# First modulation weights in two column halves with wk between them, and k's first products on two chunks of h

## Chip, cores and metric

One core of one Trainium2 chip runs the whole kernel. The metric is the time of one execution in device microseconds (us); lower is better. The kernel before takes 190.18 us, the median of three runs (190.03, 190.18, 190.53).

## What is computed

A transformer block with adaptive layer norm, for x of 1024 tokens by 512 columns, all in float32. Cut to what matters:

```python
mod = (silu(c) @ wmod).reshape(1, 6, 1, -1)      # wmod is 512 x 3072
sa, ca, ga, sb, cb, gb = (mod[:, i] for i in range(6))
ga, gb = floor_of_magnitude(ga, 0.25), floor_of_magnitude(gb, 0.25)
h = layernorm(x) * (1 + ca) + sa
x = x + ga * attention(h, wq, bq, wk, bk, wv, bv)   # 32 heads of 16; each token attends over its heads
h = layernorm(x) * (1 + cb) + sb
x = x + gb * ffn(h, gate, kernel, bias, lora_A, lora_B, lora_A_shared, lora_B_shared)
```

The change lies in the first 25 us or so: the layer norm of the first half of the tokens, the modulation by `sa` and `ca`, and the product of h with wk.

## The kernel before

The program is written out by hand: each engine has its own list of instructions, and semaphores order them across engines. Tokens are handled in two halves of 512 (k = 0, 1). The 512 columns are four chunks of 128 (IC = 4). A projection has four outputs o of 128 rows, each a sum over the four chunks c of h; a part (o, c) is three TensorE products (`split_product`, L1024 to L1026: high by low, low by high, high by high), since each operand is kept as a rounded high part and a low rest. A weight comes in natural rows, is transposed by TensorE (`transposes`, L1016) into PSUM, and is taken out in two steps, high (a copy) and low (a subtraction). For wk, VectorE does both (L789, L792). PSUM has eight banks, and `bank_plan` hands them out in the order of its list; a stage that takes a bank waits until the stage that had it eight places before has been emptied.

SyncE issues all loads from one queue in program order: the vector c, four row tiles of x, `wm_attn` (the columns 0 to 1023 of wmod, that is sa and ca, L336) in four row chunks of 512 KB, wk in four chunks (L338), wq in four (L341), the other four tiles of x, two of the four chunks of the rest of wmod (`wm_sum`, `wm_next`, L347), then the biases of k, q and v as nine small loads into `b_col` (L352, L355; one 4-byte element to a partition for k and q), the gate, and the last chunks of wmod and wv.

sa and ca as columns: VectorE adds the four row chunks of `wm_attn`, each weighted by silu(c) (L809, L819; the last chunk in two column halves), TensorE sums over the partitions by products with a column of ones (L1059, `mod_attn` 0 and 1), and VectorE puts the sums into `modc` (L829, L830). ScalarE makes h from the transposed, normalised x (`h_t`, L547) and its high part (L554), GpSimd its low part (L447, `h_split`). TensorE transposes x (`h_t(0)`), runs ten filler products (`WARM // 3`, L1052), waits for the two modulation sums, transposes wk, and then computes k for the first half of the tokens, chunk by chunk over all four outputs.

What follows k: TensorE transposes wq and the second half of x (`h_t(1)`), whose four PSUM banks are those that the four outputs of k held. ScalarE empties these (L562), adding the bias, and its list for this stage is

```python
act.wait_ge(wm_rest_in[0], 16)
nc.scalar.activation(wm_sum, wm_sum, ACT.Copy, scale=silu[:, 2 * IC:2 * IC + 1]).then_inc(wm_begun, 1)
act.wait_ge(b_col_in, 16 * (2 * IC + 1))
project("k", 0, k_n, 0)
project("k", 1, k_n, 0)
take_hi("wq_t", 0, wq_hi)
project("k", 2, k_n, 0)
take_hi("wq_t", 1, wq_hi)
project("k", 3, k_n, 0)
```

Only behind the last transposes of `h_t(1)` come the products of q for the first half.

Of the kernel before, what the change touches and what calls it, by code (L numbers as in the profile page):

```python
# [4 lines left out]
F32 = mybir.dt.float32  # L5
F32R = mybir.dt.float32r
ALU = mybir.AluOpType
# [18 lines left out]
def bank_plan(NB, IC, NSH, NCT):  # L26


    def half(k, n):
        return range(k * n, (k + 1) * n)  # L30

    uses = [("h_t", i, "a") for i in half(0, IC)]
    uses += [("mod_attn", i, "v") for i in range(2)]
    uses += [("wk_t", i, "v") for i in range(IC)]
    uses += [("k", i, "a") for i in half(0, IC)]
# [30 lines left out]
def adaln_block(nc, x, wq, bq, wk, bk, wv, bv, gate, kern, bias, lora_a, lora_b, lora_as, lora_bs, cond, wmod, out):  # L66
# [37 lines left out]
    with ExitStack() as ctx:  # L104
# [91 lines left out]
        xn2 = xn2_r.rearrange("p (j n) -> p j n", j=NBH)  # L196
        wm_attn = chunked(wm_attn_r)
        wk_nat, wq_nat, wv_nat = chunked(wk_nat_r), chunked(wq_nat_r), chunked(wv_nat_r)
        sign_tmp = wm_next[0][:, 0:hid]
# [38 lines left out]
        cond_in = sem("cond_in")  # L238
        wm_attn_in = [sem(f"wm_attn_in{c}") for c in range(IC)]
        wm_rest_in = [sem(f"wm_rest_in{c}") for c in range(IC)]  # L240
# [73 lines left out]
        def emptied(stage, i):  # L314
# [3 lines left out]
            return (dve_emptied if who == "v" else act_emptied), sum(1 for w in uses[:u + 1] if w[2] == who)  # L318

        block = ctx.enter_context(nc.Block())  # L320

        @block.sync
        def _(sp):
# [198 lines left out]
        def _(act):  # L522
# [56 lines left out]
            for n, j in enumerate(XN_ACT):  # L579
                nc.scalar.activation(xn[0][:, j, :], xn[0][:, j, :], ACT.Identity, bias=shift[:, n:n + 1],  # L580
                                     scale=rstd[:, j:j + 1]).then_inc(xn_by_act, 1)
            act.wait_ge(*emptied("mod_attn", 0))
# [161 lines left out]
        def _(dve):  # L744
# [39 lines left out]

            def take_wk(o):
                dve.wait_ge(psum_written, written("wk_t", o))
                src = bank("wk_t", o).rearrange("p (i n) -> p i n", i=IC)
                hi, lo = (t.rearrange("p (i o n) -> p o i n", i=IC, o=IC)[:, o] for t in (wk_hi, wk_lo))
                nc.vector.tensor_copy(hi, src).then_inc(w_hi_made, 1)  # L789
                weights_taken[0] += 1  # L790
                dve.wait_ge(w_hi_made, weights_taken[0])
                nc.vector.tensor_tensor(lo, src, hi.bitcast(F32), ALU.subtract).then_inc(dve_emptied, 1)  # L792

            def take_lo(stage, i, hi, lo):
# [12 lines left out]
                                           op0=ALU.mult, op1=ALU.mult).then_inc(shift_ready, 1)  # L807
            dve.wait_ge(wm_attn_in[0], 16)
            link(nc.vector.tensor_scalar(wm_attn[:, 0], wm_attn[:, 0], silu[:, 2 * IC:2 * IC + 1], None, ALU.mult))  # L809
            nc.vector.tensor_scalar(xn[0][:, 0, :], xn[0][:, 0, :], mv_v[:, 0, 0:1], rstd[:, 0:1],  # L810
                                    ALU.subtract, ALU.mult).then_inc(xn_ready, 1)
            for c in range(1, IC):
                dve.wait_ge(wm_attn_in[c], 16)

                for i in range(1 if c + 1 < IC else 2):
                    total, chunk = wm_attn[:, 0], wm_attn[:, c]
                    if c + 1 == IC:
                        total, chunk = (t.rearrange("p (u i n) -> p u i n", u=2, i=2)[:, :, i] for t in (total, chunk))
                    ins = nc.vector.scalar_tensor_tensor(out=total, in0=chunk,  # L819
                                                         scalar=silu[:, 2 * IC + c:2 * IC + c + 1], in1=total,  # L820
                                                         op0=ALU.mult, op1=ALU.add)
# [5 lines left out]
            for i in range(2):  # L827
# [5 lines left out]
            for o in range(IC):  # L833
                take_wk(o)
            layer_norm_stats(NBH, NB, xn, x_in)
# [164 lines left out]
        def _(pe):  # L1000
# [37 lines left out]

            def h_t(k):
                for i in range(IC):  # L1040
                    transposes("h_t", k * IC + i, [xn[k][:, j, i * P:(i + 1) * P] for j in range(NBH)])

            pe.wait_ge(ones_made, 1)

            for n in range(WARM):
                nc.tensor.matmul(bank("wk_t", 1)[:, 0:P], ones[:], ones[:], start=True, stop=True)
            pe.wait_ge(ident_made, 1)
            pe.wait_ge(xn_ready, NBH - len(XN_ACT))
            pe.wait_ge(xn_by_act, len(XN_ACT))
            h_t(0)  # L1050
            for n in range(WARM // 3):
                nc.tensor.matmul(bank("wk_t", 1)[:, 0:P], ones[:], ones[:], start=True, stop=True)  # L1052
            for i in range(2):

# [6 lines left out]
                ins.then_inc(psum_written, 1)  # L1061
            for o in range(IC):
# [3 lines left out]
            for c in range(IC):  # L1066
                pe.wait_ge(h_split, c + 1)
                for o in range(IC):
                    if c == 0:
                        pe.wait_ge(*emptied("wk_t", o))  # L1070
                    ins = project_part(take("k", o) if c == 0 else bank("k", o), 0, o, c, wk_hi, wk_lo)
                    if c == IC - 1:
                        ins.then_inc(psum_written, 1)
# [3 lines left out]
            h_t(1)  # L1077
            for i in range(IC):
# [162 lines left out]
```

## Time and profile before

| | |
|---|---|
| runs | 190.18 us median (190.03 to 190.53) |
| profiled execution | 191.63 us, of which the span of the trace is 189.8 us |
| TensorE busy | 180.8 us (95%) |
| VectorE, ScalarE, GpSimd busy | 120.4, 104.5, 87.4 us |
| moved by DMA | 27.95 MB, mean 147 GB/s |
| mean granted clock of TensorE | 0.99 |

The span starts before the first instruction's work, and all positions below are microseconds from its start. PE is TensorE, DVE VectorE, ACT ScalarE, POOL GpSimd; SPq is the queue of SyncE, which issues the DMAs. A row of the timeline merges neighbouring instructions of one line: start, duration, line, operation, tiles, count, and in brackets how long the engine had been idle before and what ended that. The busy share counts overlapping instructions once. The granted clock is 1.00 for 2.4 GHz and 0.50 for 1.2 GHz.

### The profile page before, as it was taken

To read this page: it belongs to the slowest core of one execution; us is meant where nothing else is said; L and a number is where in the kernel's file an instruction comes from. 1 tells how busy PE (TensorE), PEld (TensorE's weight loads), DVE (VectorE), ACT (ScalarE), POOL (GpSimd) and SP (SyncE) were. 2 spreads that over 40 slices of the span, in tenths; PEclk is the share of its full clock that TensorE was granted. 3 is DMA by queue.
4 is the path that set the end of the run, shared out by engine and by line. 5 is a ranking of instruction groups with operands and counts; after the bars stand their busy time and mean duration, and the time that the engine had idled before them with its cause. 6 is when DMAs were issued, how large, how long until landed. Compare 5 with 4: busy or idle time off the path is not lost.

```text
span 189.8 us, 3335 instructions
## 1 busy us (share of the span) xinstructions
PE 180.8 (95%) x1326; PEld 154.6 (81%) x1326; DVE 120.4 (63%) x193; ACT 104.5 (55%) x177; POOL 87.4 (46%) x59
## 2 busy tenths in 40 slices
PE   6997999799999999999999999999999899999993
PEld 6997778688778898888799879964989688888892
DVE  4674994792193277972026977579948587955543
ACT  8623914995124688354366486795674445444410
POOL 1000797099600297984007994945199042420000
PEclk9999699999999999999999999999999999999999
DMA  4999998968197059599859937969690001111112
GB/s 125 372 299 271 301 388 262 409 157 106 45 129 102 3 96 122 78 164 134 89 96 130 297 146 232 185 132 264 176 122 4 0 2 55 55 60 55 61 68 94
DMA packets 24848, 27.95 MB, mean 147 GB/s; under 512 B 12000, under 2 KB 16480, under 8 KB 24192
## 3 DMA queue, kind: packets, MB, share of 16 engines
q1 hardware_dynamic: 24832, 27.74, 63.1%
q8 instruction: 10, 0.16, 0.4%
q14 instruction: 6, 0.05, 0.1%
HBM read 17.24 MB, written 2.10 MB: 102 GB/s over the span
## 4 chain that ended last, share of the span: by engine, by line
PE 76%; DVE 10%; DMA 6%; POOL 3%; SPq 2%; issue 2%; ACT 2%; DVEq 0%
PE ps L1024 15%; PE ps L1026 15%; PE ps L1025 15%; PE ps L1108 8%; PE ps L1016 7%; DMA wm_attn<-in_L_wmod_dram 6%; PE ps L1205 4%; PE ps L1122 4%; PE ps L1161 3%; POOL ctx_c L491 3%; DVE xres L943 2%; DVE xn L779 1%; DVE wk_lo L792 1%; DVE wk_hi L789 1%; DVE stats L768 1%
## 5 line engine op out<-in xcount | busy, mean ns | idle before, releaser
L452 POOL MEMSET diag<- 128x2048 f32 x8 | 14.4, 1823 | 20.8 <-PE ps L1016 20.7
L477 POOL TENSOR_TENSOR steps<-steps,rmax 128x1024 f32<-128x1024 f32 x8 | 15.3, 1925 | 12.0 <-DVE rmax L889 12.0
L447 POOL TENSOR_TENSOR hT_lo<-h_full,hT_hi 128x512 fp32r<-128x512 f32 x8 | 12.1, 1528 | 18.5 <-ACT hT_hi L554 18.5
L698 ACT ACTIVATE h_full<-ps,modc 128x128 f32<-128x128 f32 x32 | 12.1, 456 | 13.3 <-PE ps L1016 13.3
L519 POOL TENSOR_TENSOR xres<-xres,bias_bc 128x512 f32<-128x512 f32 x8 | 12.3, 1563 | 13.0 <-DVE xn L779 13.0
L484 POOL TENSOR_TENSOR steps<-steps,rinv 128x1024 f32<-128x1024 f32 x8 | 15.3, 1918 | 3.8 <-DVE rinv L899 3.8
L889 DVE TENSOR_REDUCE rmax<-steps 128x32 f32<-128x1024 f32 x8 | 9.6, 1199 | 11.8 <-ACT steps L525 11.8
L562 ACT ACTIVATE k<-ps,b_col 128x512 f32<-128x512 f32 x8 | 9.3, 1184 | 12.6 <-PE ps L1026 10.2
L1108 PEld LDWEIGHTS ps<-diag,q 128*64 128x64 f32 x256 | 14.6, 192 | 1.2 <-issue 1.2
L1108 PE MATMUL ps<-diag,q 128*64 128x128 f32 x256 | 14.9, 277 | 0.6 <-issue 0.6
L1122 PEld LDWEIGHTS ps<-diag,steps 128*64 128x64 f32 x256 | 13.9, 137 | 1.1 <-issue 1.1
L1122 PE MATMUL ps<-diag,steps 128*64 128x128 f32 x256 | 14.4, 273 | 0.0
L628 ACT ACTIVATE steps<-steps 128x1024 f32<-128x1024 f32 x8 | 8.5, 1066 | 10.0 <-POOL steps L477 10.0
L1024 PE MATMUL ps<-kern_lo,h_hi 128*128 128x512 f32 (+1 forms) x36 | 14.0, 388 | 0.0
L1024 PE MATMUL ps<-hT_lo,wk_hi 128*128 128x512 f32 x32 | 13.6, 426 | 0.4 <-DVE wk_lo L792 0.4
L491 POOL TENSOR_TENSOR ctx_c<-ctx_c,ga_col 128x512 f32<-128x512 f32 x8 | 10.0, 1282 | 8.4 <-DVE ctx_c L913 8.4
L1026 PE MATMUL ps<-kern_hi,h_hi 128*128 128x512 f32 (+1 forms) x36 | 13.3, 370 | 0.0
L1025 PE MATMUL ps<-kern_hi,h_lo 128*128 128x512 f32 (+1 forms) x36 | 13.2, 366 | 0.0
L895 DVE TENSOR_REDUCE rsum<-steps 128x32 f32<-128x1024 f32 x8 | 9.7, 1216 | 5.3 <-ACT steps L628 5.3
L568 ACT ACTIVATE v<-ps,b_col 128x512 f32<-128x512 f32 x8 | 9.3, 1187 | 6.7 <-PE ps L1026 6.6
L1026 PE MATMUL ps<-hT_hi,wk_hi 128*128 128x512 f32 x32 | 12.7, 398 | 0.0
L1025 PE MATMUL ps<-hT_hi,wk_lo 128*128 128x512 f32 x32 | 12.7, 397 | 0.0
(140 smaller groups left out, 460.0 us busy)
## 6 DMA issues: line engine op xcount, KB each, us to landing
wm_next<-in_L_wmod_dram SPq DMA_DIRECT2D x3, 1024.0 KB, 8.9
x<-_attn_hidden_states_dram SPq DMA_DIRECT2D x8, 256.0 KB, 8.3
wm_attn<-in_L_wmod_dram SPq DMA_DIRECT2D x4, 512.0 KB, 7.7
diag<-k SPq DMA_DIRECT2D x16, 128.0 KB, 4.7
q<-q SPq DMA_DIRECT2D x16, 128.0 KB, 4.9
diag<-v SPq DMA_DIRECT2D x8, 256.0 KB, 7.3
xres<-_attn_hidden_states_dram SPq DMA_DIRECT2D x2, 1024.0 KB, 10.0
out_dram<-xres SPq DMA_DIRECT2D x7, 256.0 KB, 2.0
```

The source lines that it names most:

```text
L447: nc.gpsimd.tensor_tensor(hT_lo[k][:, c], h_full[:, c], hT_hi[k][:, c].bitcast(F32), ALU.subtract).then_inc(h_split, 1)
L452: nc.gpsimd.memset(diag_s[k][:, s, :], 0.0).then_inc(diag_zero, 1)
L477: nc.gpsimd.tensor_tensor(rows, rows, rmax[:, c % 2 * RCH:(c % 2 + 1) * RCH].unsqueeze(2).to_broadcast([P, RCH, H]), ALU.subtract).then_in ...
L484: nc.gpsimd.tensor_tensor(rows, rows, rinv[:, c % 2 * RCH:(c % 2 + 1) * RCH].unsqueeze(2).to_broadcast([P, RCH, H]), ALU.mult).then_inc(no ...
L491: nc.gpsimd.tensor_tensor(part, part, ga_col[:].unsqueeze(1).unsqueeze(1).to_broadcast([P, QUAD, n * GB, D]), ALU.mult).then_inc(ctx_gated, 1)
L519: nc.gpsimd.tensor_tensor(x_j, x_j, bias_bc[:], ALU.add).then_inc(biased, 1)
L1016: ins = nc.tensor.transpose(dst[0:m, n * k:(n + 1) * k], src, ident[0:k, 0:k])
L1024: nc.tensor.matmul(dst, a_hi, b_lo, start=start, stop=False)
L1025: nc.tensor.matmul(dst, a_lo, b_hi, start=False, stop=False)
L1026: return nc.tensor.matmul(dst, a_hi, b_hi, start=False, stop=stop)
L1108: ins = nc.tensor.matmul(dst[r, n * P:(n + 1) * P].rearrange("p (e c) -> p e c", c=IC), q2_g[:, g], diag_k[k][:, g], start=True, stop=True)
L1122: ins = nc.tensor.matmul(to[r, n], pT_g[k][:, g, r], diag_v[k][:, g, 2 * y:2 * y + 2], start=True, stop=True)
```

## The change

`wm_attn` is loaded as eight DMAs of 256 KB: first the four row chunks of column half 0 (columns 0 to 255 of sa and of ca), then three chunks of wk, then the four row chunks of half 1, then the last chunk of wk. A half takes two runs of 256 columns (1 KB each) from each row, where one run of 1024 columns (4 KB) was taken. VectorE sums each half by itself. TensorE's order becomes: modulation half 0, two chunks of h, wk 0 and 1, the other two chunks of h transposed, wk 2, k's parts (0,0), (1,0), (2,0), wk 3, and modulation half 1 among k's parts with chunk 1. The filler products behind `h_t(0)` are left out. ScalarE takes over the high parts of wk 2 and 3.

```diff
-    uses = [("h_t", i, "a") for i in half(0, IC)]
-    uses += [("mod_attn", i, "v") for i in range(2)]
-    uses += [("wk_t", i, "v") for i in range(IC)]
+    uses = [("mod_attn", 0, "v"), ("h_t", 0, "a"), ("h_t", 1, "a"), ("wk_t", 0, "v"), ("wk_t", 1, "v")]
+    uses += [("h_t", 2, "a"), ("h_t", 3, "a"), ("wk_t", 2, "v"), ("wk_t", 3, "v"), ("mod_attn", 1, "v")]
...
-            for c in range(IC):
-                sp.dma_start(wm_attn[:, c, :], wm[:, c, 0:2 * hid]).then_inc(wm_attn_in[c], 16)
-            for c in range(IC):
+            def load_wm_attn(i):
+                for c in range(IC):
+                    sp.dma_start(wm_attn_i[:, c, :, i], wm[:, c, 0:2 * hid].rearrange("p (u i n) -> p u i n", u=2, i=2)[:, :, i]
+                                 ).then_inc(wm_attn_in[i * IC + c], 16)
+            def load_wk(c):
                 sp.dma_start(wk_nat[:, c, :],
                              wk.rearrange("(h c d) n -> c d h n", c=IC, d=D)[c]).then_inc(wk_in[c], 16)
+            load_wm_attn(0)
+            for c in range(IC - 1):
+                load_wk(c)
+            load_wm_attn(1)
+            load_wk(IC - 1)
...
             act.wait_ge(*emptied("mod_attn", 0))
-            h_t(0)
-            h_high_part(0)
-            h_t(1)
+            for i in range(2):
+                h_t(i)
+                h_high_part(i)
+            for o in range(2, IC):
+                wk_high_part(o)
             act.wait_ge(*emptied("mod_attn", 1))
             for i in range(2, IC):
                 h_t(i)
-            for i in range(1, IC):
                 h_high_part(i)
...
+            sum_modulation(0, [0])
+            nc.vector.tensor_scalar(xn[0][:, 0, :], xn[0][:, 0, :], mv_v[:, 0, 0:1], rstd[:, 0:1],
+                                    ALU.subtract, ALU.mult).then_inc(xn_ready, 1)
+            sum_modulation(0, range(1, IC))
+            take_modulation(0)
+            for o in range(2):
+                dve.wait_ge(psum_written, written("wk_t", o))
+                link(nc.vector.tensor_copy(wk_parts(o)[0], bank("wk_t", o).rearrange("p (i n) -> p i n", i=IC)))
+                wk_low_part(o)
+            sum_modulation(1, range(2))
+            weights_taken[0] += 1
+            dve.wait_ge(w_hi_made, weights_taken[0])
+            wk_low_part(2)
+            sum_modulation(1, range(2, IC))
+            weights_taken[0] += 1
+            dve.wait_ge(w_hi_made, weights_taken[0])
+            wk_low_part(3)
+            take_modulation(1)
             layer_norm_stats(NBH, NB, xn, x_in)
...
-            h_t(0)
-            for n in range(WARM // 3):
-                nc.tensor.matmul(bank("wk_t", 1)[:, 0:P], ones[:], ones[:], start=True, stop=True)
...
+            modulation(0)
+            pe.wait_ge(xn_ready, NBH - len(XN_ACT))
+            pe.wait_ge(xn_by_act, len(XN_ACT))
+            h_t(0, range(2))
+            wk_t(0)
+            wk_t(1)
+            h_t(0, range(2, IC))
+            wk_t(2)
+            for o in range(IC - 1):
+                k_part(o, 0)
+            wk_t(IC - 1)
+            k_part(0, 1)
+            modulation(1)
+            k_part(1, 1)
+            k_part(2, 1)
+            k_part(IC - 1, 0)
+            k_part(IC - 1, 1)
+            for c in range(2, IC):
+                for o in range(IC):
+                    k_part(o, c)
```

The lines left out before `modulation(0)` are the old order: both modulation sums, the four chunks of wk, then k chunk by chunk over all four outputs. `wk_high_part(o)` and `wk_low_part(o)` are the two halves of the old `take_wk(o)`.

## Rows read from the trace of the kernel before

**Rows 1.** The page: busy time, share of the span and instructions of TensorE.
```profile
PE 180.8 (95%) x1326; PEld 154.6 (81%) x1326; DVE 120.4 (63%) x193; ACT 104.5 (55%) x177; POOL 87.4 (46%) x59
```

**Rows 2.** Waits of TensorE in the span: us in total, times, longest.
```profile
PE ps L1016 <- ACT k L562: 1.1, 2, 0.8
...
PE ps L1205 <- ACT a_cat L718: 0.7, 1, 0.7
PE ps L1108 <- issue: 0.6, 1, 0.6
PE ps L1024 <- DVE wk_lo L792: 0.4, 1, 0.4
```

**Rows 3.** Timeline of TensorE, 16 to 38 us.
```profile
16.07 1.95 PE L1059 MATMUL ps<-ones,wm_attn 128*128 128x1 f32 x16 [1.09 <-DVE wm_attn L819]
...
20.41 0.78 PE L1024 MATMUL ps<-hT_lo,wk_hi 128*128 128x512 f32 x1
...
32.97 1.91 PE L1016 MATMUL ps<-ident,wq_nat 128*128 128x128 f32 x16
...
36.03 0.66 PE L1016 MATMUL ps<-ident,x 128*128 128x128 f32 x4 [0.28 <-ACT k L562]
37.51 0.66 PE L1016 MATMUL ps<-ident,x 128*128 128x128 f32 x4 [0.82 <-ACT k L562]
37.92 0.47 PE L1024 MATMUL ps<-hT_lo,wq_hi 128*128 128x512 f32 x1
```

**Rows 4.** Timeline of ScalarE, 27 to 38 us.
```profile
27.88 2.01 ACT L594 ACTIVATE wm_sum<-wm_sum,silu 128x2048 f32<-128x2048 f32 x1 [0.81 <-DMA wm_sum<-in_L_wmod_dram]
32.27 2.19 ACT L562 ACTIVATE k<-ps,b_col 128x512 f32<-128x512 f32 x2 [2.39 <-DMA b_col<-in_L_attn_bv_dram]
34.24 0.65 ACT L538 ACTIVATE wq_hi<-ps 128x512 fp32r<-128x512 f32 x1
...
36.30 1.16 ACT L562 ACTIVATE k<-ps,b_col 128x512 f32<-128x512 f32 x1
```

**Rows 5.** The last bias load (L355): issue in ns with its start, and us from there to landing.
```profile
L355 SPq DMA_DIRECT2D b_col<-in_L_attn_bv_dram x1: 2157/2157/2157, 25.1 to 25.1; - x1
...
DMA to landing us min/median/max: 7.2/7.2/7.2
```

**Rows 6.** DMA queue in five stretches (5-5.6, 10-11, 14-20, 25-27, 41-43 us): packets, MB, share.
```profile
q1 hardware_dynamic: 132, 0.24, 104.2%
...
q1 hardware_dynamic: 116, 0.43, 104.6%
...
q1 hardware_dynamic: 863, 1.57, 105.4%
...
q1 hardware_dynamic: 119, 0.86, 103.4%
...
q1 hardware_dynamic: 385, 0.36, 83.4%
```

**Rows 7.** Stretches: busy us of PE, PEld, DVE, ACT, POOL; granted clock, DMA share, GB/s.
```profile
6.00:8.00 2.00, 2.00 (x21) 2.00 (x20) 1.64 (x6) 0.88 (x2) 0.00 (x0) 1.00 0.92 352
...
18.00:20.00 2.00, 2.00 (x15) 1.83 (x14) 1.64 (x5) 1.97 (x4) 1.05 (x1) 0.69 1.07 260
20.00:22.00 2.00, 2.00 (x8) 1.71 (x7) 1.93 (x4) 2.00 (x5) 0.76 (x2) 0.50 1.06 257
...
33.00:38.00 5.00, 3.90 (x34) 3.42 (x32) 3.78 (x5) 5.00 (x8) 0.00 (x0) 1.00 1.00 416
```

**Rows 8.** Timeline of VectorE, 12 to 24 us.
```profile
12.66 1.28 DVE L819 SCALAR_TENSOR_TENSOR wm_attn<-wm_attn,silu 128x1024 f32<-128x1024 f32 x1 [0.74 <-DMA wm_attn<-in_L_wmod_dram]
15.27 1.41 DVE L819 SCALAR_TENSOR_TENSOR wm_attn<-wm_attn,silu 128x512 f32<-128x512 f32 x2 [1.32 <-DMA wm_attn<-in_L_wmod_dram]
...
23.24 0.69 DVE L792 TENSOR_TENSOR wk_lo<-ps,wk_hi 128x512 fp32r<-128x512 f32 x1
```

**Rows 9.** Timeline of SyncE's queue, 3 to 20 us.
```profile
3.19 1.87 SPq L336 DMA_DIRECT2D wm_attn<-in_L_wmod_dram  x4
5.11 2.87 SPq L338 DMA_DIRECT2D wk_nat<-in_L_attn_wk_dram  x4
...
15.01 4.26 SPq L352 DMA_DIRECT2D b_col<-in_L_attn_bk_dram  x4
```

More of the change, by code:

```diff
@@ L197, in adaln_block @@
         wm_attn = chunked(wm_attn_r)
+        wm_attn_i = wm_attn_r.rearrange("p (c u i n) -> p c u i n", c=IC, u=2, i=2)
         wk_nat, wq_nat, wv_nat = chunked(wk_nat_r), chunked(wq_nat_r), chunked(wv_nat_r)
@@ L238, in adaln_block @@
         cond_in = sem("cond_in")
-        wm_attn_in = [sem(f"wm_attn_in{c}") for c in range(IC)]
+        wm_attn_in = [sem(f"wm_attn_in{c}") for c in range(2 * IC)]
         wm_rest_in = [sem(f"wm_rest_in{c}") for c in range(IC)]
@@ L318, in emptied, with wk_parts @@
             return (dve_emptied if who == "v" else act_emptied), sum(1 for w in uses[:u + 1] if w[2] == who)
+        def wk_parts(o):
+            return [t.rearrange("p (i o n) -> p o i n", i=IC, o=IC)[:, o] for t in (wk_hi, wk_lo)]
         block = ctx.enter_context(nc.Block())
@@ L581, in _, with wk_high_part @@
                                      scale=rstd[:, j:j + 1]).then_inc(xn_by_act, 1)
+            def wk_high_part(o):
+                act.wait_ge(psum_written, written("wk_t", o))
+                nc.scalar.activation(wk_parts(o)[0], bank("wk_t", o).rearrange("p (i n) -> p i n", i=IC),
+                                     ACT.Copy).then_inc(w_hi_made, 1)
             act.wait_ge(*emptied("mod_attn", 0))
-            h_t(0)
-            h_high_part(0)
-            h_t(1)
+            for i in range(2):
[3 more added lines that the diff above has]
+                wk_high_part(o)
             act.wait_ge(*emptied("mod_attn", 1))
@@ L783, in _, with wk_low_part @@
             weights_taken = [0]
[L785 to L792, printed above, removed]
+            def wk_low_part(o):
+                hi, lo = wk_parts(o)
+                nc.vector.tensor_tensor(lo, bank("wk_t", o).rearrange("p (i n) -> p i n", i=IC), hi.bitcast(F32),
+                                        ALU.subtract).then_inc(dve_emptied, 1)
             def take_lo(stage, i, hi, lo):
@@ L807, in _, with sum_modulation @@
                                            op0=ALU.mult, op1=ALU.mult).then_inc(shift_ready, 1)
[L808 to L821, printed above, removed]
+            def sum_modulation(i, chunks):
+                for c in chunks:
+                    dve.wait_ge(wm_attn_in[i * IC + c], 16)
+                    total, weight = wm_attn_i[:, 0, :, i], silu[:, 2 * IC + c:2 * IC + c + 1]
+                    if c == 0:
+                        ins = nc.vector.scalar_tensor_tensor(out=total, in0=total, scalar=weight, op0=ALU.mult,
+                                                             in1=ones[:, 0:1].unsqueeze(1).to_broadcast([P, 2, hid // 2]),
+                                                             op1=ALU.mult)
+                    else:
+                        ins = nc.vector.scalar_tensor_tensor(out=total, in0=wm_attn_i[:, c, :, i], scalar=weight, in1=total,
+                                                             op0=ALU.mult, op1=ALU.add)
                     if c + 1 < IC:
@@ L825, in _, with take_modulation @@
                         ins.then_inc(mod_summed, 1)
-            for i in range(2):
+            sum_modulation(0, [0])
+            nc.vector.tensor_scalar(xn[0][:, 0, :], xn[0][:, 0, :], mv_v[:, 0, 0:1], rstd[:, 0:1],
+                                    ALU.subtract, ALU.mult).then_inc(xn_ready, 1)
+            sum_modulation(0, range(1, IC))
+            def take_modulation(i):
                 dve.wait_ge(psum_written, written("mod_attn", i))
@@ L831, in _ @@
                                         ALU.add).then_inc(dve_emptied, 1)
-            for o in range(IC):
-                take_wk(o)
+            take_modulation(0)
[12 more added lines that the diff above has]
+            take_modulation(1)
             layer_norm_stats(NBH, NB, xn, x_in)
@@ L1037, in project, with h_t, modulation @@
                 ins.then_inc(psum_written, 1)
-            def h_t(k):
-                for i in range(IC):
+            def h_t(k, chunks):
+                for i in chunks:
                     transposes("h_t", k * IC + i, [xn[k][:, j, i * P:(i + 1) * P] for j in range(NBH)])
-            pe.wait_ge(ones_made, 1)
-            for n in range(WARM):
-                nc.tensor.matmul(bank("wk_t", 1)[:, 0:P], ones[:], ones[:], start=True, stop=True)
-            pe.wait_ge(ident_made, 1)
-            pe.wait_ge(xn_ready, NBH - len(XN_ACT))
-            pe.wait_ge(xn_by_act, len(XN_ACT))
-            h_t(0)
-            for n in range(WARM // 3):
-                nc.tensor.matmul(bank("wk_t", 1)[:, 0:P], ones[:], ones[:], start=True, stop=True)
-            for i in range(2):
+            def modulation(i):
                 pe.wait_ge(mod_summed, i + 1)
@@ L1061, in _, with wk_t, k_part @@
                 ins.then_inc(psum_written, 1)
-            for o in range(IC):
+            def wk_t(o):
                 pe.wait_ge(wk_in[o], 16)
                 transposes("wk_t", o, [wk_nat[:, o, i * P:(i + 1) * P] for i in range(IC)])
-            for c in range(IC):
+            def k_part(o, c):
                 pe.wait_ge(h_split, c + 1)
-                for o in range(IC):
[L1069 to L1073, printed above, removed]
+                if c == 0:
+                    pe.wait_ge(*emptied("wk_t", o))
+                ins = project_part(take("k", o) if c == 0 else bank("k", o), 0, o, c, wk_hi, wk_lo)
+                if c == IC - 1:
+                    ins.then_inc(psum_written, 1)
+            pe.wait_ge(ones_made, 1)
+            for n in range(WARM):
+                nc.tensor.matmul(bank("wk_t", 1)[:, 0:P], ones[:], ones[:], start=True, stop=True)
+            pe.wait_ge(ident_made, 1)
+            modulation(0)
[16 more added lines that the diff above has]
+            for c in range(2, IC):
+                for o in range(IC):
+                    k_part(o, c)
             pe.wait_ge(wq_in, 16 * IC)
@@ L1076, in _ @@
             pe.wait_ge(xn_ready, XN_DVE)
-            h_t(1)
+            h_t(1, range(IC))
             for i in range(IC):
```

## The prediction, made before the changed kernel was built or timed

> **What bounds the kernel now.** I read the page first. TensorE is busy for 180.8 of 189.8 us [rows 1], so a saving at the start is worth its full length only if TensorE has nothing else to wait for behind it. TensorE's waits give the places [rows 2]: from 38 us to the end there are only two, 0.7 and 0.6 us, so a delay or a gain of q's first product (37.92 us) [rows 3] passes to the end nearly one for one. The question is what decides when that product starts.
>
> The timeline of TensorE around the change shows the modulation sums at 16.07 us behind VectorE, and k's first product at 20.41 us [rows 3]; wk's last low part ends at 23.93 us, which stalls the first pass of k by 0.4 us [rows 8, 2]. These are what the edit moves. Then I followed k's consumer. TensorE leaves k at 32.97 us, transposes wq and x, and waits twice, 0.28 and 0.82 us, both times for ScalarE's emptying of k [rows 3]. ScalarE's timeline explains this: its first k (L562) starts at 32.27 us, after 2.39 us of idleness that ended with a DMA, the last of the bias loads [rows 4]. From there ScalarE has no gap until the fourth output of k ends at 37.46 us (36.30 + 1.16), and TensorE's last four transposes follow at 37.51 us and q at 37.92 us [rows 4, 3]. So q's start is the landing of `b_col` (32.27) plus 5.65 us, and the landing is confirmed from the other side: the bias load of v was issued at 25.1 us and took 7.2 us [rows 5]. k's first output was complete some 2 us before TensorE left k at 32.97 us (nine more products at 0.23 us), so before ScalarE could use it. The stage that the change speeds up is therefore not what ends last; the DMA queue is.
>
> **The early part of the change.** Half 0 of the modulation weights is 1 MB. The third and fourth chunks of `wm_attn` started their sums at 12.66 and 15.27 us [rows 8], with 1.5 and 2 MB of it loaded; with 1 MB to go instead of 2 the sum can be complete some 2 us after 10.6, so near 12.6 instead of the first half's 16.0. Half the sixteen one-column products of 1.95 us take 1.0 us [rows 3], h's chunk needs ScalarE and GpSimd (some 0.8, 0.6 and 1.3 us), and I put k's first part at 16.5 to 17.5 us, 3 to 4 us earlier. The rest of k is held by half 1, which I expect at 18 to 19 us, and wk 3 behind it: VectorE sums the last chunk (0.7 us), takes wk 3 (0.7 us) and half 1 (0.3 us), and then h chunks 2 and 3 come through ScalarE and GpSimd by 25 to 26 us. TensorE has k's parts with chunks 0 and 1 (24 products) to do meanwhile, and then 24 products at 0.23 us, 5.5 us. k ends at 30.5 to 31.5 us, not 33.1: some 2 us earlier. That is an estimate from those rows, and it need not be sharp: what k gains, TensorE then waits for `b_col`. wq's transposes (1.9 us) end near 33, and k's first bank is free no earlier than 32.27 + 1.1 us. Removing the filler products costs nothing, as they filled a wait for VectorE. VectorE gains work (one more 0.7 us sum pass, less the two high parts of wk, 1.4 us, that ScalarE takes over), all ahead of its statistics on the second half of x, which wait for x in any case. GpSimd keeps its four low parts. Gain of all this on the path: 0.
>
> **The DMA queue.** This is the term that I count. Bytes are the same, all in the one queue ahead of the biases. What changes is the run: 512 packets of 4 KB become 2048 of 1 KB. The price of a packet comes from stretches in which one size dominates [rows 6]: time is share x 16 engines x length, number is bytes by size.
> - 2 KB (x, 5 to 5.6 us): 1.042 x 16 x 0.6 = 10.0 us for 0.24 MB, 117 packets: 85 ns.
> - 4 KB (`wm_attn`, 10 to 11 us): 16.7 us for 0.43 MB, 105 packets: 159 ns.
> - 8 KB (rest of wmod, 25 to 27 us): 33.1 us for 0.86 MB, 105 packets: 315 ns.
> - 2 KB of wk and wq (14 to 20 us): 101 us for 1.57 MB, 767 packets: 132 ns; these gather rows across the heads.
> - 1 KB (k to the diagonal, on-chip, 41 to 43 us): 26.7 us for 0.36 MB, 351 packets: 76 ns.
>
> The first two give 74 ns for 2 KB and 11 ns to each packet, so a 1 KB packet costs 48 ns. Four of them are 192 against 159 ns, 33 ns more for each of 512 rows, over 16 engines 1.06 us. The 4 and 8 KB packets leave only 3 ns of fixed cost: 3 x 3 ns x 32 = 0.3 us, the lower bound. The upper: half of wk's packet, 66 ns, gives (264 - 159) x 32 = 3.4 us; the on-chip 76 ns gives 4.6 us. The rows nearest to the new loads are x and `wm_attn` themselves, plain rows onto 128 partitions, so I take 0.9 us, a little under the fit as its two stretches are short.
>
> The Trainium skill (DMA: Bandwidth & Descriptors, section Why small descriptors are slow) puts it as about three cycles of overhead to a packet beside one cycle per 32 bytes. By that, 1 KB costs 35 cycles and 4 KB 131, so four small ones are 7% dearer, and 2 MB at 5.1 us (512 x 159 ns / 16) would cost 0.35 us more instead of 0.9; an estimate from that page. The rows' own fit between 2 and 4 KB says more, that between 4 and 8 KB about the page's.
>
> SyncE also issues four more DMAs, at 0.47 us each (1.87 us for four) [rows 9], perhaps 0.7 with two runs to a row as wk's took (2.87 us for four). Everything behind `wm_attn` is issued 2 to 3 us later. That is hidden: wk was issued at 5 us while the queue had work to 15 us and more, and the bias issues, which stretched over 15 to 27 us with 0.6 to 2.3 us apiece, are held back by the full queue and not by SyncE: the last took 2.16 us to issue [rows 5]. If this cover were missing, the whole 2 us would go onto `b_col`.
>
> So `b_col` lands near 33.2 us, q starts near 38.8 us, and the sum is 0 + 0.9 us. Against the profiled execution that is 189.8 + 0.9 = 190.7 us of span and 191.63 + 0.9 = 192.5 us in all; the runs' median lies 1.45 us below the profiled execution, so I forecast 191.1 us.
>
> **Rivals.**
> 1. The forecast: `b_col` later by 0.6 to 1.4 us, and nothing else; 191.1 us (190.8 to 191.6). Chance 0.40.
> 2. The wait costs the clock as well. Between 33 and 38 us TensorE was busy 3.90 of 5 us at full clock [rows 7]. With k done 2 us earlier and `b_col` 0.9 us later, it has only the four groups of transposes, 0.66 us each, from 33 to 38.8 us. After the one-column products and their wait, at 18 to 22 us, the clock was 0.69 and then 0.50 (1.2 GHz): 0.31 x 2 + 0.50 x 2 = 1.6 us of full-speed work lost [rows 7]. The same over q's first products gives 191.1 + 1.6 = 192.7, or less if part of it falls on the waits. Against it: 3.90 us of busy time did keep the clock, and no row shows where it gives way. Chance 0.20. [...]
> 3. The small packets cost next to nothing (the 4 and 8 KB fit, 0.3 us): no measurable change, 190.5 us. Measurable is 0.3% or 0.57 us. Chance 0.22.
> 4. They cost as much as wk's gathered packets do: 190.2 + 3.4 = 193.6 us. Chance 0.05.
> 5. Faster. From 6 to 8 us, as `wm_attn` begins, the DMA share falls to 0.92 where the neighbours reach 1.0 or more [rows 7]: 0.08 x 2 x 16 = 2.6 us of engine time. If it falls on two of the sixteen engines, they run 1.3 us behind for the rest, and a load counts as landed when its last engine is done. Smaller loads with wk between could close that gap. `b_col` would then land at 33.2 - 1.3 = 31.9 us, and the time is 189.8 us; it is measurably faster only once the gap closed exceeds 0.9 + 0.6 = 1.5 us, or if the packets are cheap as in 3: 190.18 + 0.3 - 1.3 = 189.2 us. Nothing shows that the order of the loads made the gap. Chance 0.13.
>
> A case in which k itself is late is covered: it may end as late as before, 33.1 us, without a price. It would need half 1 some 2 us later than I put it.
>
> **Numbers.** Slower is 1, 2, 4 and a little less than all of them for their soft edges: 0.62. Same is 3 and those edges: 0.25. Faster is 5: 0.13. The range runs from 189.7 (most of 5) to 192.9 us (most of 2); what lies outside is 4 and the far parts of 2 and 5.
>
> **What would show it.** k's first product at 16.5 to 17.5 and last at 30.5 to 31.5 us; ScalarE's first L562 still ended by a DMA of `b_col`, at 33.2 us, with more idle time before it; TensorE idle for some 2 us before `h_t(1)`; q's first product 5.65 us behind the landing; the mean 1 KB packet at 48 ns; the clock 1.00 from 33 to 45 us, else rival 2. The prediction is wrong if L562 starts with the end of k instead of with `b_col`, or if `b_col` lands by 32.3 us.

## The result, and the profile after

The changed kernel takes 192.04 us, the median of four runs (190.91, 192.02, 192.06, 193.76), against 190.24 us for the kernel before in the same comparison: ratio 1.0089, 95% interval 1.0049 to 1.0129. Slower, by more than the 0.9 us forecast. Measured again beside the experiments, in twelve runs, it is 190.65 us (189.98 to 192.20) against 190.18: ratio 1.0024, interval 1.0000 to 1.0048. The size therefore depends on which executions one catches, and a part of this document is about why. Ratios leave out executions more than 1.5% above the fastest of the same kernel (192.12 us of e4_after_bias, 193.55 us of e5_order and 193.07 us of the kernel before); medians hold them. The profiled execution took 192.02 us with a span of 190.2 us, 0.4 us over that of before.

TensorE's busy time and the slices of its clock, from the page of the changed kernel (the first answers to [rows 1]):

```profile
PE 180.8 (95%) x1306; PEld 154.6 (81%) x1306; DVE 120.7 (63%) x194; ACT 105.9 (56%) x179; POOL 87.5 (46%) x59
...
PEclk9999669999999999999999999999999999999999
```

The same work, and two slices at 0.6. The profile of before, from which the prediction was read, has one such slice and a mean clock of 0.990; of 105 further executions of that kernel one is as low (0.991), and all others have 0.997 or more. The timeline of TensorE, which answers to [rows 3]:

```profile
11.95 1.02 PE L1079 MATMUL ps<-ones,wm_attn 128*128 128x1 f32 x8 [0.41 <-DVE wm_attn L833]
...
16.43 0.50 PE L1054 MATMUL ps<-hT_lo,wk_hi 128*128 128x512 f32 x1 [0.34 <-POOL hT_lo L461]
...
19.87 0.47 PE L1054 MATMUL ps<-hT_lo,wk_hi 128*128 128x512 f32 x1 [1.71 <-issue]
...
22.88 1.70 PE L1079 MATMUL ps<-ones,wm_attn 128*128 128x1 f32 x8
...
34.08 1.91 PE L1046 MATMUL ps<-ident,wq_nat 128*128 128x128 f32 x16
...
37.97 0.66 PE L1046 MATMUL ps<-ident,x 128*128 128x128 f32 x4 [0.68 <-ACT k L576]
38.38 0.47 PE L1054 MATMUL ps<-hT_lo,wq_hi 128*128 128x512 f32 x1
```

k's first product comes 4 us earlier (16.43 against 20.41 us). Then TensorE stands still for 1.71 us ahead of part (2,0), and k ends 1.1 us later than before (34.08 against 32.97). VectorE's timeline says what it stood still for:

```profile
16.43 0.69 DVE L807 TENSOR_TENSOR wk_lo<-ps,wk_hi 128x512 fp32r<-128x512 f32 x1
17.04 1.22 DVE L829 SCALAR_TENSOR_TENSOR wm_attn<-wm_attn,silu,ones 128x512 f32<-128x512 f32 x1
18.29 0.75 DVE L833 SCALAR_TENSOR_TENSOR wm_attn<-wm_attn,silu 128x512 f32<-128x512 f32 x1
19.08 0.69 DVE L807 TENSOR_TENSOR wk_lo<-ps,wk_hi 128x512 fp32r<-128x512 f32 x1
```

The low part of wk 2 (19.08 us) stands in VectorE's list behind the first two passes over half 1. TensorE's 1.71 us are labelled "issue", but they end at 19.87 us, just behind this row's end (19.77 us), and part (2,0) waits for it by the program: the label hides a wait. The stretches of the changed kernel (columns as in [rows 7]):

```profile
18.00:20.00 2.00, 0.29 (x2) 0.16 (x2) 1.93 (x4) 0.00 (x0) 0.00 (x0) 1.00 1.06 269
20.00:22.00 2.00, 2.00 (x8) 1.65 (x9) 1.18 (x2) 0.17 (x1) 0.00 (x0) 0.63 1.05 323
22.00:24.00 2.00, 2.00 (x9) 1.78 (x8) 0.69 (x1) 0.43 (x1) 0.00 (x0) 0.50 1.10 430
24.00:26.00 2.00, 2.00 (x7) 1.71 (x8) 1.39 (x5) 1.09 (x2) 0.00 (x0) 0.50 1.01 418
26.00:28.00 2.00, 2.00 (x8) 1.59 (x7) 1.60 (x7) 1.97 (x4) 1.55 (x2) 0.66 1.00 354
```

Behind the idle stretch the clock falls to 1.2 GHz and stays there to 27.4 us (from 20.5 us, by these shares). The full-speed work lost is 2 x (0.37 + 0.50 + 0.50 + 0.34) = 3.4 us, twice the 1.6 us that the kernel before lost in its profile [rows 7]. ScalarE's first emptying of k, the row that answers to [rows 4]:

```profile
32.29 2.19 ACT L576 ACTIVATE k<-ps,b_col 128x512 f32<-128x512 f32 x2 [1.61 <-PE ps L1056]
```

It was ended by k's product, not by the bias load, and the bias load of v (which answers to [rows 5]) had landed at 25.4 + 5.7 = 31.1 us, 1.2 us earlier than before:

```profile
L369 SPq DMA_DIRECT2D b_col<-in_L_attn_bv_dram x1: 908/908/908, 25.4 to 25.4; - x1
...
DMA to landing us min/median/max: 5.7/5.7/5.7
```

Both are what the prediction named as signs of its being wrong. The change was slower, as forecast, but in this execution by another way. The profile doesn't stand for all four: 192.06 us came at a clock of 0.999, so the clock does not explain that one, and no trace of it was kept.

### The profile page after: what moved, and what is told of

It reads as the page before. It is cut to its first block, busy times and chain, and to the rows that moved or that the text cites. A ratio compares the mean times of both kernels' runs of the same rounds, so it can differ in the third digit from the quotient of the medians.

```text
span 190.2 us, 3306 instructions
## 1 busy us (share of the span) xinstructions
PE 180.8 (95%) x1306; PEld 154.6 (81%) x1306; DVE 120.7 (63%) x194; ACT 105.9 (56%) x179; POOL 87.5 (46%) x59
## 4 chain that ended last, share of the span: by engine, by line
PE 78%; DVE 9%; POOL 3%; ACT 3%; issue 3%; DMA 2%; SPq 1%; ACTq 0%
PE ps L1054 16%; PE ps L1056 16%; PE ps L1055 16%; PE ps L1155 8%; PE ps L1046 6%; PE ps L1252 4%; PE ps L1169 4%; PE ps L1208 3%; POOL ctx_c L505 3%; DVE stats L788 2%; DMA x<-_attn_hidden_states_dram 2%; DVE xres L973 2%; DVE xn L799 1%; PE ps L1079 1%; ACT k L576 1%
## 5 line engine op out<-in xcount | busy, mean ns | idle before, releaser
L1054 PE MATMUL ps<-hT_lo,wk_hi 128*128 128x512 f32 x32 | 14.3, 446 | 2.1 <-issue 1.7
L1056 PE MATMUL ps<-hT_hi,wk_hi 128*128 128x512 f32 x32 | 13.4, 418 | 0.0
L1055 PE MATMUL ps<-hT_hi,wk_lo 128*128 128x512 f32 x32 | 13.2, 412 | 0.0
```

The lines of the kernel that those rows point to most:

```text
L1054: nc.tensor.matmul(dst, a_hi, b_lo, start=start, stop=False)
L1055: nc.tensor.matmul(dst, a_lo, b_hi, start=False, stop=False)
L1056: return nc.tensor.matmul(dst, a_hi, b_hi, start=False, stop=stop)
```

## The experiments

Each was compared with the kernel before on the same chip, but not all on one chip. The numbers of all are together in this table; positions are of each run's one profiled execution, whose time is given too, as some are far from their median. "Low clock" counts the executions whose mean granted clock was 0.991 or less; all others have 0.997 or more. The kernel before has 105 executions, in the three comparisons and in b0_before, with 1 such (1 of 47 on chip 5, 0 of 58 on chip 2).

| run | chip | median us | ratio (95%) | low clock | profiled us | k ends | biases land | q starts |
|---|---|---|---|---|---|---|---|---|
| b0_before | 5 | 190.40 | 1.0004 (0.9983-1.0025) | 0 of 12 | 191.03 | 33.21 | 31.92 | 37.62 |
| e0_after | 2 | 190.65 | 1.0024 (1.0000-1.0048) | 1 of 12 | 190.27 | 31.74 | 31.17 | 36.85 |
| e1_split | 2 | 190.44 | 1.0012 (0.9989-1.0035) | 0 of 12 | 190.76 | 32.61 | 31.58 | 37.23 |
| e2_fill | 2 | 190.37 | 1.0020 (0.9998-1.0042) | 0 of 12 | 190.38 | 31.45 | 31.20 | 36.90 |
| e3_bias | 2 | 190.22 | 0.9997 (0.9978-1.0016) | 0 of 12 | 189.68 | 31.72 | 26.50 | 36.02 |
| e4_after_bias | 5 | 189.89 | 0.9985 (0.9959-1.0011) | 5 of 12 | 191.44 | 33.57 | 26.48 | 37.92 |
| e5_order | 5 | 191.23 | 1.0046 (1.0017-1.0076) | 6 of 12 | 193.55 | 30.37 | 31.75 | 37.72 |
| e6_order_bias | 5 | 189.41 | 0.9968 (0.9945-0.9991) | 2 of 12 | 189.75 | 31.72 | 27.06 | 36.33 |
| e7_order_fill | 2 | 190.67 | 1.0026 (1.0008-1.0044) | 0 of 12 | 190.54 | 30.16 | 31.27 | 37.06 |
| e8_runs512 | 2 | 191.73 | 1.0106 (1.0063-1.0150) | 3 of 6 | 193.99 | 32.03 | 33.27 | 39.12 |
| e9_bias_late | 2 | 197.00 | 1.0342 (1.0293-1.0392) | 4 of 4 | 197.60 | 31.97 | 35.92 | 41.85 |
| e10_best | 2 | 189.29 | 0.9961 (0.9941-0.9982) | 0 of 12 | 188.84 | 30.61 | 28.85 | 35.41 |

**The two kernels again.** The kernel before against itself:

> The kernel before against itself: a second profile of it and the spread of the comparison. In the profile read for the prediction the clock was at 1.2 GHz for 3.4 us and the bias loads landed at 32.27 us; the profiled execution was 1.4 us above the median. Theory C (near-equal limits): in an execution at full clock k ends near 31.8 us, as in the run with the early bias loads (31.72), q starts at 36 to 37 us, and the span is 188 to 188.7 us. Ratio 1.000 within 0.002.

The span was 189.2 us, so the theory's 188.7 was not met in this execution, at full clock all the time: its modulation sums came as late as in the first profile (the one-column products at 16.29 us), and k ended at 33.2 us. From q's start to the end of the span, it took 151.6 us, and 151.9, 151.8 and 151.65 us in the profiles of before, after and e0_after. All of the difference between these executions lies ahead of q, and a span can be turned into q's start: a median execution of before, 190.2 us and so 188.4 us of span, starts q near 36.6 us. Both profiles of the kernel before are later than its median.

The changed kernel again:

> The changed kernel once more, for its spread and a second profile. Theory A (the clock): k's products run at 1.2 GHz for some 7 us (20.9 to 27.8 us in the first profile), k ends at 34.1 us, and the end of k, not the bias load, sets q's start: expected about 1.0 to 2 us slower than before, with the slow stretch of the clock longer than before's 3.4 us. Theory B (the loads): the bias loads land later than 32.3 us in most executions, and the first profile, where they landed at 31.1 us, was a lucky one: expected a landing at 33 us or later and ScalarE's first k ended by that DMA.

Theory A fits three of sixteen executions of the changed kernel (192.20, 192.02 and 193.76 us at a clock of 0.991, 0.982, 0.991); the other thirteen, the unexplained 192.06 us among them, have a mean of 190.63 us against 190.21 for the 104 of before, 0.4 us more. In the profile of this run TensorE stood still at the same place for as long as in the first, and yet the clock never fell:

```profile
20.10 0.47 PE L1054 MATMUL ps<-hT_lo,wk_hi 128*128 128x512 f32 x1 [1.72 <-issue]
```

So this wait alone doesn't decide it. k ended at 31.74 us, and ScalarE waited for the biases as predicted:

```profile
31.16 2.23 ACT L576 ACTIVATE k<-ps,b_col 128x512 f32<-128x512 f32 x2 [2.11 <-DMA b_col<-in_L_attn_bv_dram]
```

q followed at 36.85 us, 5.69 us behind the landing (5.65 forecast).

**The split loads alone.**

```diff
             for c in range(IC):
-                sp.dma_start(wm_attn[:, c, :], wm[:, c, 0:2 * hid]).then_inc(wm_attn_in[c], 16)
+                for i in range(2):
+                    sp.dma_start(wm_attn_i[:, c, :, i], wm[:, c, 0:2 * hid].rearrange("p (u i n) -> p u i n", u=2, i=2)[:, :, i]
+                                 ).then_inc(wm_attn_in[c], 16)
...
```

> The kernel before with one edit: each of the four row chunks of the modulation weights is loaded as two column halves (1 KB runs), in the old order, with everything else as before. Theory B (small packets delay the queue): 0.4 to 1.2 us slower, with the bias loads landing at 33 us. Theory A (the loads are not what costs): no change within 0.3 us, or a little faster if, as in the first profile of the change, no DMA engine lags and the bias loads land near 31.1 us.

No difference that the comparison can tell (1.0012, interval across 1), and the biases landed at 31.58 us, so neither expectation is excluded in full; Theory B's 33 us is. The last bias load shows what the queue's bytes don't. Its issue by SyncE, in b0_before and then here:

```profile
L355 SPq DMA_DIRECT2D b_col<-in_L_attn_bv_dram x1: 2152/2152/2152, 24.8 to 24.8; - x1
```
```profile
L358 SPq DMA_DIRECT2D b_col<-in_L_attn_bv_dram x1: 901/901/901, 25.7 to 25.7; - x1
```

It is issued later here, as longer work ahead of it would have it, but the issue itself takes 0.90 us and not 2.15, and so ends 0.4 us earlier. In all nine profiles with these loads in their old place, the two of before among them, the landing follows the end of this issue by 4.7 to 5.0 us.

**Runs of 512 bytes.** The same with `u=4`, that is four runs to a row:

> As e1_split, but each load takes four runs of 128 columns (512 bytes) to a row: 4096 packets for the modulation weights in place of 512 (before) or 2048 (e1_split). By the prediction's fit of the packet price (11 ns to a packet) the biases land 1.4 us later than in e1_split, near 33.0 us, and the kernel is 1.2 to 2 us slower than before. If a packet costs only 3 ns beyond its bytes, as the 4 and 8 KB packets gave: 0.4 us later than e1_split and less than 0.7 us slower than before.

1.7 us slower, landing 1.7 us behind e1_split's, ScalarE's first k ended by it (33.33 us). This is the direct evidence that shorter runs delay the queue and that, once late enough, the queue sets the end. Two reservations: three of the six executions lost clock (the other three have a median of 191.53 us), and the profiled one, 193.99 us, is the slowest of the six, so its landing may be later than most. The queue's totals from 8 to 10 us, one run after the other: e8_runs512, then e1_split, then b0_before.

```profile
q1 hardware_dynamic: 1172, 0.58, 120.5%
```
```profile
q1 hardware_dynamic: 738, 0.71, 110.4%
```
```profile
q1 hardware_dynamic: 222, 0.81, 101.3%
```

Less the small ones (33, 41 and 24 packets of under 512 bytes), a packet took 1.205 x 32 us / 1139 = 34 ns at 512 bytes, 51 ns at 1 KB and 164 ns at 4 KB; 48 was forecast for 1 KB. But a share of 1.10 means that packets overlap, so the price on the queue is better read from the bytes: 0.58, 0.71 and 0.81 MB in 2 us put 2.1 MB at 7.2, 5.9 and 5.2 us. That is an estimate of 0.7 us for the change's runs of 1 KB and 2.0 us for 512 bytes, each from one stretch of 2 us.

**The biases early and late.** The nine loads moved ahead of the rest of the modulation weights, in the kernel before:

```diff
+            for n, bias_row in enumerate((bk, bq)):
...
+            sp.dma_start(b_col[:, 2 * IC:3 * IC], bv.rearrange("(p c) -> p c", c=IC),
...
             def load_wm(chunks):
...
             load_wm((0, 1))
-            for n, bias_row in enumerate((bk, bq)):
...
-            sp.dma_start(b_col[:, 2 * IC:3 * IC], bv.rearrange("(p c) -> p c", c=IC),
...
```

> The kernel before with one edit: the nine bias loads are issued ahead of the two chunks of the rest of the modulation weights instead of behind them. They then land by 27 us or so. If the bias landing alone had set q's start in the kernel before (as predicted), q can start earlier by what the next limit allows: TensorE leaves k at 33.1 us, and in the changed kernel's profile q followed the end of k by 4.3 us, so 37.4 instead of 37.9 us: 0.4 to 0.6 us faster. If the bias landing never mattered: no change. If it were the only limit: over 1 us faster.

No change (0.9997), less than the 0.4 us expected. So in the median execution of before the biases are not what q waits for, or not they alone. In this profile ScalarE did not wait for them, and q followed k's end by 4.3 us (31.72 to 36.02); that k's end is the other limit in the median execution too is inferred. The same edit in the changed kernel:

> The changed kernel with the nine bias loads ahead of the rest of the modulation weights. Theory B (the bias landing hides k's gain, as predicted): with it out of the way the changed kernel is 1.5 to 2 us faster than before. Theory C (k itself ends no earlier: 31.74 us in the changed kernel's full-clock profile, 31.72 us in the old order): q starts 4.3 us behind k's end, near 36.0 us, so 0.5 to 0.8 us earlier than in the changed kernel and level with before within 0.4 us.

Here it matters. At a clock above 0.991 the seven executions have a median of 189.53 us, against 190.67 in the changed kernel: 1.1 us are gained, more than Theory C's 0.8 and less than Theory B's 1.5 against before (0.6 are left). The rest goes to the clock: five executions of twelve are low, with a median of 190.88 us, and in the profiled one the clock was at 0.67 from 20 to 22 us and 0.50 to 24 us, where the changed kernel's drop also began. And late, in the kernel before, behind the last two chunks of wmod:

> The kernel before with the nine bias loads behind the last two chunks of the modulation weights, so about 2 MB or 5 us later. If the landing of the biases passes one for one into q's start once it is the last to come (5.65 us from landing to q), and q's start into the end: landing near 36.5 to 37 us, 4 to 5 us slower, or more by up to 1.7 us if the clock drops in the longer wait. If something else can hide it: less than 3 us slower.

```profile
35.97 2.10 ACT L562 ACTIVATE k<-ps,b_col 128x512 f32<-128x512 f32 x2 [7.37 <-DMA b_col<-in_L_attn_bv_dram]
```

The landing went from 31.9 us in b0_before to 35.9 us, q from 37.6 to 41.9: one for one. The total rose by more, 7.0 us, and by more than the 6.7 us at most that were expected. All four executions lost clock: in the profile it was at 0.81 from 38 to 40 us and then at 0.50 to 46 us, behind 7.4 us of idleness of ScalarE and a TensorE busy for 3.6 of 8 us.

**The idle time of TensorE in the k stage.**

```diff
-            for o in range(IC - 1):
+            for o in range(2):
                 k_part(o, 0)
+            pe.wait_ge(*emptied("h_t", 0))
+            for n in range(7):
+                nc.tensor.matmul(bank("mod_attn", 1)[:, 0:P], ones[:], ones[:], start=True, stop=True)
+            k_part(2, 0)
```

> The changed kernel with seven filler products of 128 columns (ones by ones) put where TensorE stood idle from 18.2 to 19.9 us, ahead of k's part (2,0). Theory A (the wait costs the clock): the clock stays at 1.00 or is low for less than 3.4 us, k ends 2 to 3 us earlier, near 31.5 us, and the kernel is 1.0 to 1.6 us faster than the changed one, so level with before or up to 1 us faster. Theory B (the loads): no difference to the changed kernel.

The clock stayed up in all twelve. On the same chip it did so in eleven of twelve of e0_after, so that shows nothing by itself; low were 2 of 4 in the first comparison and 5 of 12 in e4_after_bias, on chip 5. The median is no better than e0_after's beyond its spread (190.37 against 190.65 us): at full clock the biases are the limit (31.20 us, q at 36.90), as in e0_after. The expected 1 us was measured against an execution with the drop.

**Half 1 summed earlier.**

```diff
-            sum_modulation(1, range(2))
+            sum_modulation(1, range(IC))
...
             wk_low_part(2)
-            sum_modulation(1, range(2, IC))
...
-                        ins = nc.vector.scalar_tensor_tensor(out=total, in0=total, scalar=weight, op0=ALU.mult,
...
+                        ins = nc.vector.tensor_scalar(total, total, weight, None, ALU.mult)
...
-            for o in range(IC - 1):
+            for o in range(2):
                 k_part(o, 0)
             wk_t(IC - 1)
             k_part(0, 1)
-            modulation(1)
             k_part(1, 1)
+            modulation(1)
+            k_part(2, 0)
             k_part(2, 1)
```

> The changed kernel with VectorE summing all of half 1 ahead of wk 2 and 3 (and its first pass as a plain scaling in place of a product with a column of ones), and TensorE taking modulation half 1 and k's parts (0,1), (1,1) ahead of (2,0). Theory C: the changed kernel loses k's early start inside the k stage, where chunk 2 of h waits for half 1 behind VectorE's work (split 3 at 26.1 us, then 5.6 us of products); here that comes 1.5 to 2 us earlier and k ends at 29.7 to 30.3 us, but the bias landing at 31.2 us now sets q at 36.85 us: no change of more than 0.3 us against the changed kernel. Theory D (k's end sets q in most executions): 1 us or more faster than the changed kernel.

k does end at 30.37 us, 1.4 us earlier, and the kernel is slower than before all the same: 191.23 us. TensorE's timeline and its stretches:

```profile
33.10 0.63 PE L1043 MATMUL ps<-ident,x 128*128 128x128 f32 x4 [0.82 <-ACT k L576]
33.96 0.65 PE L1043 MATMUL ps<-ident,x 128*128 128x128 f32 x4 [0.23 <-ACT k L576]
35.46 0.83 PE L1043 MATMUL ps<-ident,x 128*128 128x128 f32 x4 [0.84 <-ACT k L576]
36.95 1.11 PE L1043 MATMUL ps<-ident,x 128*128 128x128 f32 x4 [0.65 <-ACT k L576]
```
```profile
34.00:36.00 2.00, 1.16 (x8) 0.82 (x8) 1.97 (x2) 2.00 (x4) 0.00 (x0) 0.95 0.99 418
36.00:38.00 2.00, 1.35 (x7) 1.05 (x6) 1.90 (x4) 2.00 (x4) 0.00 (x0) 0.50 1.01 421
38.00:40.00 2.00, 2.00 (x7) 1.51 (x6) 2.00 (x3) 1.94 (x4) 1.88 (x2) 0.50 0.97 247
40.00:42.00 2.00, 2.00 (x6) 1.61 (x5) 1.97 (x2) 1.97 (x4) 2.00 (x2) 0.50 0.94 183
```

This is rival 2 of the prediction, as written: k is done, TensorE waits for ScalarE, which waited for the biases, the clock falls just before 36 us, and q's products run at half of it. Six of twelve executions are low, at a median of 192.0 us; the other six have 190.55, the level of the changed kernel, as the expectation of no gain behind the biases has it. With fillers in that wait:

```diff
+                    if k == 1 and i in (0, 1, 2):
+                        dst = take("h_t", k * IC + i)
+                        for n in range(4):
+                            nc.tensor.matmul(dst[:, 0:P], ones[:], ones[:], start=True, stop=True)
                     transposes("h_t", k * IC + i, [xn[k][:, j, i * P:(i + 1) * P] for j in range(NBH)])
```

> The run e5_order with four filler products ahead of each of the first three groups of transposes of the second half of x, after their waits for ScalarE, so that they fill the idle time before q. Theory E (the idle time ahead of q lets the clock drop, which cost e5_order its gain: 1.2 GHz from 35.9 us for 6.8 us in its profile): the clock stays at 1.00 behind 34 us and the time falls from 191.2 to 190.2 us or so. If the drop had nothing to do with TensorE's idle time: still 191 us.

TensorE's stretch ahead of q in it:

```profile
34.00:36.00 2.00, 2.00 (x20) 2.00 (x19) 1.97 (x3) 2.00 (x3) 0.00 (x0) 1.00 1.02 430
```

None of twelve is low and the median falls to 190.67 us, somewhat less than expected. 6 of 12 against 0 of 12 is beyond chance, and the edit changes nothing but TensorE's idle time. But e5_order ran on chip 5 and this run on chip 2, where e0_after, too, lost clock less often than e4_after_bias did on chip 5. That the chip made the difference was not excluded: against it, the kernel before kept its clock in 46 of 47 executions on chip 5, and e8_runs512 and e9_bias_late lost it on chip 2. The idle time is the likely cause, not a shown one.

**Both limits moved.** The edits of e5_order and of e4_after_bias together:

> Both edits: half 1 summed and used earlier, and the bias loads early. Theory C: k ends near 30 us and q starts near 34.3 us, some 2 us earlier than in the kernel before, so 1.5 to 2 us faster (ratio near 0.990). If only one of the two limits were real, it would be no faster than the run with that limit's edit alone.

0.6 us faster than before, not 2. In its profile the clock was at 0.84, 0.50 and 0.81 in the three stretches of 2 us from 12 us (k ended at 31.72), but that is not what held the median: ten of twelve executions kept it, and they have 189.39 us, no better than the 189.53 of e4_after_bias at full clock. By the expectation's own test, then, the second edit added nothing that shows. A limit that both may share is seen in the profile: ScalarE came to k at 30.67 us because the scaling of `wm_sum`, whose load now came behind the biases, stood ahead. The last run has e5_order's edit, puts the nine loads between the two chunks of wmod, and adds fillers:

```diff
-            load_wm((0, 1))
+            load_wm((0,))
             for n, bias_row in enumerate((bk, bq)):
...
+            load_wm((1,))
...
-            for n in range(WARM):
+            for n in range(WARM + 4):
...
+                    if k == 1 and i in (1, 2):
+                        dst = take("h_t", k * IC + i)
+                        for n in range(3):
+                            nc.tensor.matmul(dst[:, 0:P], ones[:], ones[:], start=True, stop=True)
```

> The best combination: e5_order with the nine bias loads between the first two chunks of the rest of the modulation weights (so that the chunk that ScalarE scales first is not delayed, as it was in e6_order_bias, where it landed at 28.7 us and ScalarE reached k only at 30.67 us), four more filler products at the start and three ahead of the second and third groups of transposes of the second half of x. k ends near 30 us, ScalarE reaches k at 29 to 29.5 us, q starts at 34.7 to 35.2 us: 1 to 1.8 us faster than before. If the clock drops all the same: no faster than e6_order_bias (0.7 us).

ScalarE's timeline in it:

```profile
27.40 2.02 ACT L615 ACTIVATE wm_sum<-wm_sum,silu 128x2048 f32<-128x2048 f32 x1 [1.32 <-DMA wm_sum<-in_L_wmod_dram]
29.31 2.16 ACT L577 ACTIVATE k<-ps,b_col 128x512 f32<-128x512 f32 x2
```

189.29 us, ratio 0.9961 (0.9941 to 0.9982): 0.7 us faster than before, less than the 1 us expected. It is the lowest median of all versions, but e6_order_bias (189.41) can't be told from it; what it has beyond that is that none of twelve executions lost clock. q's 35.41 us in the profile would make 1.2 us; the other executions are spread over 188.63 to 190.02 us.

## Why the prediction was right, and where it was wrong

- **k starts 3 to 4 us earlier:** right (16.43 and 16.66 us against 20.41).
- **k ends at 30.5 to 31.5 us:** a little too early; 31.74 us at full clock, 34.08 with the drop. Missed was the place of half 1 in VectorE's list: it had landed by 16.2 us (8.9 + 7.3, issue and time to landing of its last chunk), but its sum ran from 17.0 to 21.2 us, behind two blocks of wk, and the low part of wk 2 stood among it. e5_order took 1.4 us of this back.
- **Gain on the path 0, as ScalarE waits for the biases:** right for the changed kernel at full clock (e0_after: the wait; e4_after_bias: 1.1 us faster once the biases are early). For the kernel before it was read from one profile with a late landing and a lowered clock; over its executions the bias edit gives nothing (e3_bias), which fits two limits about equal there.
- **The term of the packets, +0.9 us:** the price on the queue was near (an estimate of 0.7 us by bytes, e8_runs512 as the strong form), but the landing did not move as the sum had it. Against the two profiles of before, 32.27 and 31.92 us, it came 0.2 to 1.2 us earlier in every profile with runs of 1 KB and the bias loads in their old place (31.1 to 31.8 us). So the step that failed is "`b_col` lands near 33.2 us". Its base, 32.27 us, came from a late execution, and the queue's time was carried one for one to a landing that follows the end of the last bias load's issue: with the split loads that issue took 0.90 to 0.92 us and not 2.15 (after, e0_after, e1_split, e2_fill, e5_order, e7_order_fill). Why it became shorter was not tested, and the prediction's "held back by the full queue and not by SyncE" does not explain it.
- **Rival 5 (0.13):** the gap that it named did close. The DMA share from 6 to 8 us was 0.87 to 0.97 in the four profiles with 4 KB runs and 1.04 to 1.08 in the nine with runs of 1 KB. That this made the landing earlier is not shown: to 25 us the DMAs moved 296 GB/s on average in b0_before, against 289 in e0_after and 284 in e1_split, and yet its biases landed later than theirs. Why the share is lower there with 4 KB runs was not tested either.
- **Slower by 0.9 us:** the sign is right. At full clock it is 0.4 us (190.63 against 190.21, means of 13 and 104 executions; 0.3 us without the unexplained 192.06). The median execution of before starts q near 36.6 us, so its biases land by 31.0 us; the same working puts q near 37.0 us and the landing near 31.4 us in the changed kernel at full clock, behind by some of the packets' 0.7 us. That the 0.4 us are this is inferred from spans, as no profile caught such an execution of before. And the 192.04 us of the first comparison lie in the stated range in part by luck: the landing in its profile was 1.2 us earlier than before, not 0.9 us later, and what took the time there was a late k.
- **Rival 2, the clock (0.20):** it is in two of the four executions of the first comparison, and in the profiled one it put q 1.5 us behind e0_after's (38.38 against 36.85 us). Its place was wrong for this kernel: not the wait ahead of q but a new 1.7 us wait inside k, which the prediction did not have. In e5_order it came at the place named. The three executions with it, of 16, lie 1.4 to 3.1 us above the mean of the others. That filling the wait cures it is not shown in the k stage (0 of 12 against 1 of 12 on the same chip) and likely ahead of q (0 of 12 against 6 of 12 on another chip).

## What to carry to other kernels

Before crediting an earlier start, find what the next consumer waits for, and do so in more than one profile: where two limits lie close together, moving one alone can give nothing (e3_bias), and a shorter stage ahead of a wait can even end in a loss (e5_order). What paid here was to issue earlier the small bias loads that everything waits for: 0.6 us in the changed kernel at full clock, 0.7 us with the reordered stage. Check, too, whether the profile that a sum starts from is a typical execution: this one was not, in its time, its landing or its clock. A gain that only lengthens TensorE's wait may cost clock; compare the mean granted clock over many executions, on one chip, before and after filling such a wait.

## What the runs showed of the hardware

The same pass on VectorE, a product with a broadcast column of ones (L829), took 1.22 us at 17.26 us in e0_after and 0.74 us at 8.47 us in the same profile; the other passes of its size, 0.75 us, did not change. The plain scaling that stands in its place in e5_order did the same, 0.96 us at 17.22 us and 0.48 us at 8.69 us, so the broadcast is not the reason. GpSimd was at work at the first place (to 17.9 us) and idle at the second; whether that is the cause was not tested. The 512-byte runs kept the queue's share at 1.20 while it moved 292 GB/s against 406 for 4 KB: a share over 1 is overlap, and not throughput. TensorE stood still for 1.7 us at the same place in the two profiles of the changed kernel, and the clock fell to 0.50 behind it in one and stayed at 1.00 in the other: from one profile one can't tell that a wait is harmless.
